# The order of TensorE's work in one step of the attention, and who builds the row one-hots

### What does this kernel compute?

```python
def _L0_attn_ref(x, w_qkv, w_ky, w_proj):
    ...
    L = jnp.einsum('bhqd,bhkd->bhqk', q, k) * scale
    mask = jnp.tril(jnp.ones((t, t), dtype=L.dtype))[None, None]
    k_y = _split_heads(x @ w_ky.T)
    L_y = jnp.einsum('bhqd,bhkd->bhqk', q, k_y) * scale
    agg = jnp.sum(jnp.exp(jnp.clip(L_y, -15.0, 15.0)) * mask, axis=-1, keepdims=True) + EPS
    r = _eml(L, agg)          # log(|L| + eps) - log(agg + eps)
    w = jax.nn.softplus(r) * mask
    A = w / (jnp.sum(w, axis=-1, keepdims=True) + EPS)
    out = jnp.einsum('bhqk,bhkd->bhqd', A, v)
    ...

def _L0_ffn_ref(x, Wg, W1, b1, W2, b2):
    ...
    top1_idx = jnp.argmax(prob, axis=-1)     # each row goes to one expert
    ...

x = x + 0.5 * _L0_ffn_ref(_layernorm(x, axis=-1), ...)
x = x + _L0_attn_ref(_layernorm(x, axis=-1), ...)
x = x + 0.5 * _L0_ffn_ref(_layernorm(x, axis=-1), ...)
```

### Which lines change?

In a step with both passes, TensorE's list is reordered. Let an even and an odd step be those with s even and odd. Even: before b0, a0, b1, the output projection where one is due, weigh piece 0, a1, pieces 1 and 2, b2, a2; after b0, the projection, a0, b1, a1, piece 0, b2, piece 1, a2. Odd: before b0, piece 3, a0, b1, the transposes of the output where due, `weighed_t`, a1, b2, a2; after b0, pieces 2 and 3, a0, b1, a1, those transposes, b2, `weighed_t`, a2 (b is `scores_b`, a is `scores_a`, the digit is g). Apart from that, VectorE builds all 16 tiles of RH in three parts (6, 6 and 4 tiles) under one semaphore; before, it built 14 and GpSimd the last two.

```diff
@@ -99,8 +99,7 @@
 ROUTE_TILES = ((0, 8), (8, 16)), ((0, 8), (8, 16))
 SCORE_BANKS, RANK_BANKS, INDEX_BANK, COEF_BANK = ((2, 3), (3, 2)), ((4, 5), (5, 4)), 2, 3
 
-DVE_ROWS = ((0, 5), (5, 10), (10, 14))
-POOL_ROWS = ((14, 15), (15, 16))
+ROW_PARTS = ((0, 6), (6, 12), (12, 16))
 
 TURN_BANK = ((0, 1, 0, 1), (0, 1, 0, 7), (7, 7, 0, 1))
 
...
@@ -637,12 +635,6 @@
                                         mapm[:, :, 1:2], ALU.add))
                 pool.tensor_copy(emap[:, :], mapf).then_inc(s_pos, 1)
 
-            def row_onehots(r):
-                pool.wait_ge(s_row, r + 1)
-                for n, _ in POOL_ROWS:
-                    pool.tensor_scalar(RH[:, n, :], rows[:, :], rowno[:, n:n + 1], None,
-                                       ALU.is_equal).then_inc(s_rh, 1)
-
             def scaled_differences(r):
 
                 pool.wait_ge(s_nb, 2 * r + 2)
...
@@ -1255,9 +1245,9 @@
                 dve.tensor_tensor(TI[:, :, 1, :], TH, over_e(j128[:, :], NT), ALU.mult).then_inc(s_ti, 1)
 
                 dve.wait_ge(s_row, r + 1)
-                for n0, n1 in DVE_ROWS:
+                for n0, n1 in ROW_PARTS:
                     dve.tensor_tensor(RH[:, n0:n1, :], over_n(rows[:, :], n1 - n0), over_e(rowno[:, n0:n1], P),
-                                      ALU.is_equal).then_inc(s_rhv, 1)
+                                      ALU.is_equal).then_inc(s_rh, 1)
 
 
                 dve.wait_ge(s_ix, r + 1)
...
@@ -1647,17 +1637,12 @@
                 pe.wait_ge(s_ti, r + 1)
                 pe.wait_ge(s_tin, r + 1)
 
-                for k, (n0, n1) in enumerate(DVE_ROWS[:2] + POOL_ROWS + DVE_ROWS[2:]):
-                    if k < 2:
-                        pe.wait_ge(s_rhv, 3 * r + k + 1)
-                    elif k < 4:
-                        pe.wait_ge(s_rh, 2 * r + k - 1)
-                    else:
-                        pe.wait_ge(s_rhv, 3 * r + 3)
+                for k, (n0, n1) in enumerate(ROW_PARTS):
+                    pe.wait_ge(s_rh, len(ROW_PARTS) * r + k + 1)
                     for n in range(n0, n1):
                         last = pe.matmul(PS[:, INDEX_BANK, 0:2 * NT], RH[:, n, :],
                                          TI[:, n, :, :].rearrange("p k t -> p (k t)"),
-                                         start=k == 0 and n == n0, stop=k == 4 and n == n1 - 1)
+                                         start=k == 0 and n == n0, stop=n == NT - 1)
                 last.then_inc(s_ix, 1)
 
             def slot_coefficients(r):
...
@@ -1943,17 +1928,19 @@
                     if LAG <= s < STEPS:
                         scores_b(v, g)
                         if g == 0 and leaving(v) is not None:
+                            weigh(leaving(v), 2)
                             weigh(leaving(v), 3)
-                        if g == 1 and s > LAG:
+                        if g == 0 and s % 2 == 0 and s > LAG:
                             late(s - 1)
-                        if g == 1 and leaving(v) is not None:
+                        if g == 2 and leaving(v) is not None:
                             weighed_t(leaving(v))
+                        if g == 2 and leaving(v + 1) is not None:
+                            weigh(leaving(v + 1), 1)
+                        scores_a(s, g)
+                        if g == 1 and s % 2:
+                            late(s - 1)
                         if g == 1 and leaving(v + 1) is not None:
                             weigh(leaving(v + 1), 0)
-                        scores_a(s, g)
-                        if g == 1 and leaving(v + 1) is not None:
-                            weigh(leaving(v + 1), 1)
-                            weigh(leaving(v + 1), 2)
                     else:
                         if g == 2 and leaving(v) is not None:
                             weighed_t(leaving(v))
```

More of the change, by code:

```diff
@@ L326, in build @@
         s_rh = sem("row_onehot_ready")
-        s_rhv = sem("row_onehot_of_dve_ready")
         s_th = sem("tile_onehot_ready")
@@ L698, in _ @@
             slot_experts(0)
-            row_onehots(0)
             gather(0)
@@ L886, in _ @@
             slot_experts(1)
-            row_onehots(1)
             gather(1)
```

### What did one profiled run look like?

How to read it: one execution, slowest core, us unless ns; L and a number is a source line. 1 busy time by engine, 2 the same in 40 slices (tenths; PEclk the granted TensorE clock), 3 DMA queues, 4 the chain that set the end, 5 groups by cost and what they waited for, 6 DMA issues and landing times.

```text
span 408.4 us, 8271 instructions
## 1 busy us (share of the span) xinstructions
PE 327.9 (80%) x2412; PEld 195.4 (48%) x2412; DVE 294.6 (72%) x628; ACT 288.2 (71%) x686; POOL 211.8 (52%) x352
## 2 busy tenths in 40 slices
PE   6889999995776545888867968686988897899992
PEld 5639999742243211222322423243334364499992
DVE  5663443378879988898998899979998748444431
ACT  2815555424999999999999799994767756255561
POOL 6576645400334475568778577783530015765542
PEclk9989999997599755786978789797989999899997
DMA  8775765134478999003000030000300085576540
GB/s 243 263 236 170 216 182 169 35 109 137 123 203 215 226 238 193 0 2 84 21 1 2 0 91 14 2 0 3 103 2 2 25 278 164 169 214 203 167 132 28
DMA packets 37993, 47.61 MB, mean 117 GB/s; under 512 B 4288, under 2 KB 26816, under 8 KB 37696
## 3 DMA queue, kind: packets, MB, share of 16 engines
q1 hardware_dynamic: 33616, 36.20, 32.6%
q0 software_dynamic: 2560, 6.30, 5.0%
q10 hardware_dynamic: 1776, 4.60, 3.4%
HBM read 24.02 MB, written 6.29 MB: 74 GB/s over the span
## 4 chain that ended last, share of the span: by engine, by line
PE 43%; ACT 20%; DVE 15%; issue 8%; DMA 5%; POOL 4%; SPq 2%; ACTq 1%; POOLq 0%; DVEq 0%
PE PS L1688 11%; PE PS L1698 10%; ACT CL L1039 6%; PE PS L1844 5%; ACT R L1049 5%; DVE R L1422 5%; ACT R L1039 4%; PE PS L1617 3%; PE PS L1641 2%; PE PS L1807 2%; PE PS L1822 2%; SPq L509 2%; DVE CL L1407 2%; ACT R L1059 2%; ACT R L1070 2%
## 5 line engine op out<-in xcount | busy, mean ns | idle before, releaser
L1422 DVE TENSOR_TENSOR R<-PS,MB 128x1024 int32<-128x1024 int32 (+1 forms) x76 | 84.4, 1131 | 12.5 <-PE PS L1822 11.9
L1049 ACT ACTIVATE R<-R 128x1024 f32<-128x1024 f32 x64 | 78.9, 1283 | 10.5 <-DVE R L1422 10.3
L926 ACT ACTIVATE R<-PS,R 128x128 f32<-128x128 f32 x184 | 52.6, 368 | 43.2 <-PE PS L1688 43.2
L1807 PE MATMUL PS<-R 64*128 64x512 bf16 (+3 forms) x256 | 39.9, 368 | 39.1 <-DVE CL L1407 15.4
L1844 PE MATMUL PS<-R,V 128*32 128x256 f32 (+3 forms) x512 | 54.9, 530 | 4.0 <-ACT R L1049 4.0
L1688 PE MATMUL PS<-R 128*128 (+1 forms) x368 | 51.5, 283 | 1.1 <-DVE R L1288 0.9
L1698 PE MATMUL PS<-R 128*128 (+1 forms) x368 | 48.8, 276 | 0.7 <-ACT R L926 0.7
L1807 PEld LDWEIGHTS PS<-R 64*128 64x128 bf16 x256 | 10.8, 100 | 78.3 <-DVE CL L1407 21.0
L1822 PE MATMUL PS<-QPS,R 64*128 64x512 bf16 (+3 forms) x256 | 37.2, 343 | 11.6 <-DVE CL L1407 6.5
L1688 PEld LDWEIGHTS PS<-R 128*128 128x128 f32 x368 | 44.6, 191 | 3.9 <-DVE R L1288 1.4
L1698 PEld LDWEIGHTS PS<-R 128*128 128x128 f32 x368 | 44.7, 192 | 1.1 <-ACT R L926 1.1
(11 more groups left out here) (190 smaller groups left out, 558.9 us busy)
## 6 DMA issues: line engine op xcount, KB each, us to landing
R<-w SPq DMA_DIRECT2D x38, 258.0 KB
R<-R SPq DMA_DIRECT2D x32, 128.0 KB, 2.4
R<-R SPq DMA_DIRECT2D x16, 256.0 KB, 6.9
QPS<-R SPq DMA_DIRECT2D x32, 128.0 KB, 2.4
R<-w ACTq DMA_DIRECT2D x8, 258.0 KB
rows_d<-X SPq DMA_DIRECT2D x8, 256.0 KB, 3.7
R<-w ACTq DMA_DIRECT2D x1, 2048.0 KB, 9.5
rows_d<-R SPq DMA_DIRECT2D x8, 256.0 KB, 2.5
```

The lines of the kernel that those rows point to most:

```text
L926: last = act.activation(HT[:, k % 2, c * P:(c + 1) * P], PS[:, k % 2, c * P:(c + 1) * P], ACT.Gelu, bias=W1[:, k, F + c:F + c + 1])
L1049: act.activation(w, w, ACT.Ln, bias=1.0, scale=1.0).then_inc(s_ln, 1)
L1422: dve.tensor_tensor(weights(v)[:, :, at:at + n].bitcast(i32), PS[:, SLOTS[slot(b_fill(v, g))], 0:n].bitcast(i32), spread(mask, 1, 2), ALU. ...
L1807: last = pe.matmul(PS[:, SLOTS[slot(n)], :][:, par, at:at + (i + 1) * P], QS[rows, hp, (b * TB + i) * P:(b * TB + i + 1) * P], YS[rows, hp ...
```

### How long did it take before?

| what | before |
|---|---|
| median of 3 runs | 413.32 us (410.77 to 413.48) |
| the profiled execution: its time | 410.22 us |
| the profiled execution: its span | 408.4 us |
| busy in the span: TensorE, VectorE, ScalarE, GpSimd | 327.9, 294.6, 288.2, 211.8 us |
| busy from 160 to 275 us: TensorE, VectorE, ScalarE | 90.2, 105.9, 108.0 of 115 us |
| granted TensorE clock in five stretches from 160 to 275 us | 0.77, 0.84, 0.75, 0.91, 0.83 |

### What happened to the run time?

Run time went down by 0.83%.

| | before | after |
|---|---|---|
| median | 412.74 us (410.56 to 413.65, 14 runs) | 409.1 us (406.54 to 410.34, 14 runs) |
| ratio | | 0.9917, 95% interval 0.9896 to 0.9938 |
| the profiled execution: its time | 410.22 us | 409.16 us |
| the profiled execution: its span | 408.4 us | 407.3 us |

The change made the kernel faster by 0.83%, 3.4 us by the ratio (the two medians lie 3.6 us apart), which is within 1%.

What follows compares the result with a forecast made beforehand. It took no engine as full in the steps with both passes (ScalarE busy 108.0, VectorE 105.9 of 115 us), each idling when TensorE's scores come late. Sum: 413.3 - 3.8 (order) - 1.2 (one-hots) = 408.3 us, range 404.0 to 412.8 us.

Steps and rivals of the forecast that it cites:

- the three outcomes: Whole kernel: faster by over 1% 0.53, within 1% 0.40, slower by over 1% 0.07.
- its two terms: TensorE's order in the steps with both passes, 3.8 us gained; row one-hots ahead of the gathers, 1.2 us.
- a side term of the forecast: Row one-hots, all by VectorE: addresses about 0.6 us earlier, gather earlier, twice in the kernel, so 1.2 us.
- the sum stopped at the addresses: Ahead of the gather: addresses about 0.6 us earlier and the gather starts earlier, twice, counted as 1.2 us.
- the wait named: Steps with both passes: ScalarE waits six times before line 1059 for first-pass scores, 6.4 us; should mostly go.
- the reasons why not all of the 6.4 us come back: Same steps: VectorE's slack only 9.1 us, slots tying both engines, pieces 2 and 3 before a0 and copy, transpose before a2.

Runs made afterwards that it cites:

- changed, spreading undone: Changed kernel with only group-1 scores ahead of weigh piece 0 kept of the new order, one-hots staying with VectorE; 406.27 us, ratio 0.9902 to the kernel before.
- changed, transposes back: Changed kernel, weigh pieces still spread, with weighed-value transposes and output transposes and projection back before group-1 scores; 409.24 us, ratio 0.9938 to the kernel before.

### Why was the prediction right in its range and wrong in its parts?

The forecast was 408.3 us, from 404.0 to 412.8 us; measured were 409.1 us, inside the range. The likeliest of the three outcomes was called faster by over 1% (0.53); it was 0.83% faster, so the second one (0.40) came. That the sum lies so near is in part luck: of the 5.0 us that it forecast as gain 3.4 us came, and of its two terms one was too large and one too small. The range was also wide enough to hold the 412.74 us of the kernel before.

**The main cause of the gain is the row one-hots, which were a side term of the forecast.** With the one-hots built by VectorE alone and TensorE's order as before, the kernel took 408.86 us beside 411.48 us, 2.6 us less (1.6 to 3.7 by the interval 0.9911 to 0.9961). With the order alone it took 410.55 us, 1.1 us less (0.1 to 2.0). The forecast had 1.2 us for the one-hots and 3.8 us for the order. The profiles agree: with the whole change the two stretches from the one-hots to the first expert product are 2.3 us shorter, the twenty steps with both passes 0.2 us.

**The one-hots were undersized because the sum stopped at the addresses.** The mechanism was right: GpSimd's two tiles ended last, and TensorE waited for them. The forecast gave 0.6 us for each of the two sorts, though the ends of the two builds that it had worked out, 347.39 and 348.15 us, lie 0.76 us apart; the gather's first transfer began 0.8 us sooner after the start of the one-hots (4.21 and 4.19 us before, 3.39 and 3.38 us after). The first expert product came 1.0 us sooner ahead of the first FFN and 1.3 us ahead of the second, 17.6 us in place of 19.9 us for both. Between gather and first product lie filling products and the landing of the gather, and they became shorter too. The clock's part shows ahead of the first FFN, up to which the five kernels with VectorE's one-hots run the same instructions. From the one-hots to the first expert product they took 8.45, 8.75 and 8.82 us where the clock stayed at 1.00 during the filling products, and 9.01 and 9.18 us where it fell; the three kernels with GpSimd's tiles took 10.02, 10.18 and 11.27 us, and in each of them it fell. So about 1 us came without the clock, and up to 0.7 us more in executions where it held.

The Trainium skill, on the page "GPSIMD Engine Reference", section "4.1 Engine selection", recommends VectorE for elementwise work and calls GpSimd roughly line-rate with one input. The recommendation agrees with these traces: GpSimd took 1.63 us for two tiles, 0.8 us each, VectorE 2.52 us for sixteen, 0.16 us each. Nothing of the rate shows in GpSimd's tiles of 128 columns: the same kind of instruction took 1.04 us for 1024 columns (line 803 of the changed kernel). Why the small tiles took so long is open.

**The order was oversized: the wait named went, but over half of it came back elsewhere.** The forecast read 6.4 us of ScalarE's idle time behind weigh piece 0 (the first of TensorE's blocks of products with the values) and took 3.8 us of it as gain, a figure that it did not work out. One of the six waits, 2.8 us long and ending at 229.06 us, stood behind the output projection (2.07 us) as well as behind piece 0 (1.94 us). The wait fell to 1.2 us. In its place ScalarE's copy of the weighed values waits 2.9 us in four places, because weigh pieces 1 and 2, which the change spreads over the later scores, now stand beside piece 3 between the second pass's group 2 and that copy; in the four kernels without the spreading the profile lists no wait of the copy in these steps. In all, ScalarE's idle time in the twenty steps fell only from 7.0 to 6.0 us. The forecast had named pieces 2 and 3 ahead of the copy among the reasons why not all of the 6.4 us come back; the direction was right, and what it left of the gain was too much.

**One step of the order gained more than the whole order.** Only putting the group-1 scores ahead of weigh piece 0 in the kernel before gave 408.95 us, 3.0 us less by the ratio, against 1.1 us of the whole order. In the profiles the twenty steps took 117.5 us before, 117.3 us with the whole change, 115.9 us with that step alone and 114.6 us with that step and the one-hots; ScalarE was idle in them for 7.0, 6.0, 4.8 and 3.9 us. This last kernel took 406.27 us, ratio 0.9902 (0.9874 to 0.9930). With the pieces spread and nothing else different it took 409.24 us in the same series, ratio 0.9938 (0.9914 to 0.9962), and 117.6 us for the twenty steps. So the profiles and the two pairs of times (410.55 against 408.95 us, 409.24 against 406.27 us) point to the spreading as what gives the gain back; as the intervals of both pairs overlap, its size is not settled. That the copy's wait is the way in which it costs time is argued, not shown: with the copy put behind one group of logarithms the changed kernel took 407.6 us, 0.9874 (0.9833 to 0.9916) beside 0.9917 (0.9896 to 0.9938), but its twenty steps took 117.4 us in the profile, as long as without that move.

### What carries over to other kernels?

Ahead of a stage that cannot start without one small result (here the addresses of a gather), a microsecond counts in full and may bring more behind it, while a microsecond of one engine's wait in a steady loop of three engines is worth only what no other wait takes back. When work is moved out of the way of one reader, look at who reads the end of the moved work: here the last weigh piece released ScalarE's copy, and spreading the pieces delayed it. When a change has several moves, time the smallest one by itself.

### What was unexpected of the hardware?

TensorE's granted clock decided what a piece of work costs in these steps: piece 0 of the weighing took 1.07 us (at 225.06 us after) at the upper level (2.4 GHz) and 1.93 us (at 175.51 us) at the lower (1.2 GHz). The level also differed between executions of the same instructions. In the kernel with the one-hots alone it stayed at 1.00 from 23.3 to 29.3 us, where TensorE runs filling products, and those took 4.48 us; in the profile of the changed kernel, the same up to there, it was 0.74 and they took 5.99 us; before it was 0.72 and they took 6.16 us. Ahead of that, TensorE stands idle in front of each of its groups of products for the addresses. All eight profiles, ahead of the first FFN (the clock is that from 24.3 to 30.5 us with GpSimd's tiles, from 23.3 to 29.3 us without):

```
kernel                         idle before the groups, us   clock   filling products, us
before                         0.21, 0.40, 0.80, 0.40       0.72    6.16
one step of the order alone    0.52, 0.40, 0.80, 0.40       0.75    5.99
order alone                    0.96, 0.40, 0.80, 0.38       0.54    7.24
changed kernel                 1.07, 0.51, 0.29             0.74    5.99
changed, copy later            1.25, 0.51, 0.27             0.76    5.81
one-hots alone                 0.32, 0.51, 0.29             1.00    4.48
changed, spreading undone      0.49, 0.51, 0.29             1.00    4.48
changed, transposes back       none, 0.49, 0.29             1.00    4.48
```

The clock held in the three executions in which TensorE stood idle least. No run changed these idle times alone, so that they are the cause is argued.

The Trainium skill, on the page "TensorE: Matmul & The Clock Gate", section "A second HAM failure mode: psum-queue depth-cycling", reports of another kernel that TensorE was idle for short moments between groups of matmuls so often that the clock swung between its two levels. The rows above fit that, and so do two others: behind 24 weigh products in a row the clock went from 0.50 to 1.00, and with a pause of 0.44 us between the pieces it stayed at 0.50 and 0.60 in the same step.
